# The last batch's normalisations and channel mix, moved from one attention's block into the next one's projections

**Profile.** The page is one execution under the profiler, slowest core; times in us unless marked ns, Lnnn a source line. Parts: engine busy times, 40 slices in busy tenths (PEclk is TensorE's granted clock), DMA queues, the critical chain, the costliest instruction groups (busy, mean ns, idle before and its releaser), DMA issues. The chain is left out here.

```text
span 2571.8 us, 52147 instructions; the slowest of 8 cores (2546.9 to 2571.8 us)
## 1 busy us (share of the span) xinstructions
PE 2122.1 (83%) x17798; PEld 1350.1 (52%) x17798; DVE 1896.8 (74%) x3434; ACT 1787.8 (70%) x3808; POOL 1338.4 (52%) x949
## 2 busy tenths in 40 slices
PE   4889989889998986777777777797899989989856
PEld 1444444444444442444444444375777777777633
DVE  4777777777787773699999999613777777777542
ACT  4888888888898872567666676533787767777613
POOL 5645544445444410588888888410644545444320
PEclk8999999999999997899999999888999999999967
DMA  7999999999999990201011010030323233232200
GB/s 202 317 314 290 297 294 294 291 299 301 292 296 298 295 304 5 50 2 25 20 18 26 10 18 2 22 116 19 99 56 95 57 92 94 55 95 58 58 1 5
DMA packets 205602, 352.43 MB, mean 137 GB/s; under 512 B 27766, under 2 KB 55292, under 8 KB 203580
## 3 DMA queue, kind: packets, MB, share of 16 engines
q1 hardware_dynamic: 204620, 348.44, 46.1%
q10 hardware_dynamic: 720, 0.66, 0.1%
HBM read 161.84 MB, written 142.87 MB: 118 GB/s over the span
## 5 line engine op out<-in xcount | busy, mean ns | idle before, releaser
L667 POOL TENSOR_TENSOR l1a_prob<-l1a_ex,l1a_rec 128x1024 f32<-128x1024 f32 x256 | 514.9, 2012 | 86.5 <-ACT l1a_rec L624 86.5
L1158 DVE CUSTOM_DVE_ANT_0 l0a_ex<-l0a_ring_psum,l0a_rel 128x512 f32<-128x512 f32 x512 | 350.6, 686 | 199.0 <-PE l0a_ring_psum L974 155.8
L1118 ACT ACTIVATE l0a_pc<-l0a_pps_psum 128x640 f32<-128x640 f32 x512 | 354.7, 694 | 90.1 <-PE l0a_pps_psum L963 87.2
L1111 ACT ACTIVATE l0a_ex<-l0a_ex,l0a_ntop 128x512 f32<-128x512 f32 x512 | 366.7, 717 | 42.7 <-DVE l0a_ntop L1158 33.2
L616 ACT ACTIVATE l1a_ex<-l1a_s_psum 128x1024 f32<-128x1024 f32 x256 | 262.2, 1025 | 178.5 <-PE l1a_s_psum L531 178.1
L1165 DVE COPY l0a_et<-l0a_ring_psum 128x512 f32<-128x512 f32 x512 | 352.0, 688 | 5.1 <-PE l0a_ring_psum L981 2.4
L981 PE MATMUL l0a_ring_psum<-model_ident,l0a_ex 128*128 128x128 f32 x2048 | 313.4, 276 | 36.8 <-DVE l0a_ntop L1158 32.9
L884 POOL TENSOR_SCALAR l0a_own_k<-l0a_kk,l0a_marks 128x512 f16<-128x512 f16 x128 | 199.5, 1564 | 244.5 <-PE l0a_ring_psum L974 244.4
L581 DVE TENSOR_REDUCE l1a_top<-l1a_s_psum 128x128 bf16<-128x1024 f32 x256 | 310.9, 1215 | 8.2 <-PE l1a_s_psum L524 8.2
L588 DVE TENSOR_REDUCE l1a_total<-l1a_ex 128x128 f32<-128x1024 f32 x256 | 309.5, 1209 | 1.9 <-ACT l1a_ex L616 1.9
L981 PEld LDWEIGHTS l0a_ring_psum<-model_ident,l0a_ex 128*128 128x128 f32 x2048 | 235.5, 141 | 103.4 <-DVE l0a_ntop L1158 50.7
(11 more groups left out here) (369 smaller groups left out, 4337.9 us busy)
## 6 DMA issues: line engine op xcount, KB each, us to landing
scratch<-l0a_pc SPq DMA_DIRECT2D x512, 272.0 KB, 5.7
l0a_rel<-scratch SPq DMA_DIRECT2D x128, 1024.0 KB, 9.0
l2fw_swapped<-l2fw_raw SPq DMA_DIRECT2D x384, 64.0 KB, 2.0
l2f_vev<-model_xt SPq DMA_DIRECT2D x96, 64.0 KB, 1.9
l2f_wqkv<-in_L_ffn_Wqkv SPq DMA_DIRECT2D x3, 1536.0 KB, 7.8
l2fw_wqkv<-in_L_ffn_Wqkv SPq DMA_DIRECT2D x3, 1536.0 KB, 7.9
l1fw_w<-in_L_ffn_w SPq DMA_DIRECT2D x16, 256.0 KB, 5.4
l2f_vev<-model_xt SPq DMA_DIRECT2D x144, 16.0 KB, 1.8
```

The lines of the kernel that those rows point to most:

```text
L667: nc.gpsimd.tensor_tensor(prob[n % PROBS][:].rearrange("p b q -> p q b"), ex[n % EXS][:], rec[n % EXS][:].rearrange("p (q b) -> p q b", b= ...
L1111: nc.scalar.activation(ex[g % EXS][t][:], ex[g % EXS][t][:], ACT.Exp, scale=-1.0, bias=ntop[:, g % 2, t:t + 1]).then_inc(ex_ready, 1)
L1118: nc.scalar.activation(pc[g % KEPT][:, t, :], p_ps[t % 2][:, first_col:first_col + WIN], ACT.Copy).then_inc(pc_ready, 1)
L1158: nc.vector.tensor_tensor_reduce(ex[g % EXS][t][:], ring[content_place(TB * g + t) % RING][:], rel[g % RINGS][:, t, :], 1.0, 3.0e38, ALU.a ...
```

**Old kernel.**

| what | before |
| --- | --- |
| profiled execution | 2573.8 us |
| its span (slowest core; all cores 2546.9 to 2571.8) | 2571.8 us |
| TensorE matmul busy | 2122.1 us, 83% |
| VectorE busy | 1896.8 us, 74% |
| ScalarE busy | 1787.8 us, 70% |
| GpSimd busy | 1338.4 us, 52% |
| mean granted TensorE clock of this core | 0.953 |

**Computes.**

```python
def _L0_ffn_ref(x, W_r, W_k, W_v, mu_r, mu_k):
    x_prev = jnp.concatenate([jnp.zeros((B, 1, C), x.dtype), x[:, :-1, :]], axis=1)
    xr = mu_r * x + (1.0 - mu_r) * x_prev
    xk = mu_k * x + (1.0 - mu_k) * x_prev
    r = jax.nn.sigmoid(jnp.einsum('btc,dc->btd', xr, W_r))
    k = jnp.einsum('btc,dc->btd', xk, W_k)
    k_act = jnp.square(jax.nn.relu(k))
    return r * jnp.einsum('btc,dc->btd', k_act, W_v)

def _L1_attn_ref(x, w_q, w_k, w_v, W_o):
    q, k, v = x @ w_q, x @ w_k, x @ w_v                    # then split into 16 heads of 8
    scores = jnp.einsum('bhqd,bhkd->bhqk', Q, K)
    attn = jax.nn.softmax(scores / SCALE, axis=0)          # over the batches
    vals = jnp.einsum('bhqk,bhkd->bhqd', attn, V)
    return vals @ W_o                                      # heads merged again

x = _layernorm(x + _L0_attn_ref(x, ...), axis=-1)
x = _layernorm(x + _L0_ffn_ref(x, ...), axis=-1)
x = _layernorm(x + _L1_attn_ref(x, ...), axis=-1)
```

**Patch.** The jobs of batch 7 behind its output product leave the schedule of `l0a`. The weights of the channel mix get tiles that outlive the block, and `l1a` runs the same jobs on batch 7 between its projections of batches 0 to 7: on TensorE the first centring product ahead of batch 0, the variance ahead of batch 1, the four shifted products ahead of 2, the mixed product ahead of 4, the second centring ahead of 5, the second variance ahead of 6. The other engines have their parts at similar places. The jobs write to the PSUM tiles of the attention's output and keep their rows in four tiles of `prob`, all unused at that time. Two lists of small tiles of a later block, `ge` and `hid`, are placed in a spare part of `m.zt`, which frees SBUF.

```diff
--- before.py
+++ after.py
@@ -416,7 +416,7 @@
                                                    in1=m.xt[:, b * S:(b + 1) * S], op0=ALU.add, op1=ALU.add).then_inc(z_ready, 1)
 
 
-def batch_softmax_attention(nc, m, tag, weights):
+def batch_softmax_attention(nc, m, tag, weights, mixing):
 
 
 
@@ -447,6 +447,14 @@
         s_ready, top_ready, shifted, ex_ready, total_ready, ln_ready, rec_ready, prob_ready, pv_ready, v_filled, o_ready = (
             sem(n) for n in ("s_ready", "top_ready", "shifted", "ex_ready", "total_ready", "ln_ready", "rec_ready", "prob_ready",
                              "pv_ready", "v_filled", "o_ready"))
+        mr, mr_prev, mk, mk_prev, mv = mixing
+        cent, dev, gate, ksq = (p[:, 0:HALF, :].rearrange("p b q -> p (b q)") for p in prob)
+        job_ps = [o[:].rearrange("p h q -> p (h q)") for o in o_ps]
+        own = slice((B - 1) * S, B * S)
+        cent_made, cent_ready, square_ready, var_made, log_ready, root_ready, normed_ready, gate_made, relu_made, gate_ready, plain_ready, \
+            relu_ready, ksq_ready, mixed_made, gated_ready = (sem(n) for n in (
+                "cent_made", "cent_ready", "square_ready", "var_made", "log_ready", "root_ready", "normed_ready", "gate_made", "relu_made",
+                "gate_ready", "plain_ready", "relu_ready", "ksq_ready", "mixed_made", "gated_ready"))
         fp_ps = [[s_ps[u][:, i * HALF:(i + 1) * HALF, :] for u in range(2)] for i in range(2)]
         vp_ps = [s_ps[2][:, u * HALF:(u + 1) * HALF, :] for u in range(2)]
         flat = lambda ap: ap.rearrange("p b q -> p (b q)")
@@ -548,8 +556,43 @@
                                                 stop=(n % RUN == RUN - 1), skip_group_check=True)
                     last.then_inc(pv_ready, 1)
 
+                def centre(norm):
+                    if norm == 1:
+                        pe.wait_ge(gated_ready, 1)
+                    last = nc.tensor.matmul(job_ps[0], m.center_w[:], m.xt[:, own], start=True, stop=norm == 0)
+                    if norm == 1:
+                        last = nc.tensor.matmul(job_ps[0], m.center_w[:], gate, start=False, stop=True)
+                    last.then_inc(cent_made, 1)
+
+                def variance(norm):
+                    pe.wait_ge(square_ready, norm + 1)
+                    nc.tensor.matmul(job_ps[1], m.mean_w[:], dev, start=True, stop=True).then_inc(var_made, 1)
+
+                def shifted_product(out, now, before, made):
+                    nc.tensor.matmul(out, now[:], m.xt[:, own], start=True, stop=False)
+                    nc.tensor.matmul(out[:, 1:S], before[:], m.xt[:, own.start:own.stop - 1], start=False, stop=True).then_inc(made, 1)
+
+                def mixed():
+                    pe.wait_ge(ksq_ready, 1)
+                    nc.tensor.matmul(job_ps[1], mv[:], ksq, start=True, stop=True).then_inc(mixed_made, 1)
+
                 pe.wait_ge(weights.loaded, weights.total)
+                centre(0)
                 for b in range(B):
+                    if b == 1:
+                        variance(0)
+                    elif b == 2:
+                        pe.wait_ge(normed_ready, 1)
+                        shifted_product(job_ps[0], mr, mr_prev, gate_made)
+                        shifted_product(job_ps[1], mk, mk_prev, relu_made)
+                    elif b == 4:
+                        mixed()
+                    elif b == 5:
+                        centre(1)
+                    elif b == 6:
+                        variance(1)
+                    elif b == B - 1:
+                        pe.wait_ge(normed_ready, 2)
                     if b >= 2:
                         pe.wait_ge(lo_ready, 2 * (b - 1))
                     for i in range(2):
@@ -588,8 +631,37 @@
                     nc.vector.tensor_reduce(total[n % EXS][:], ex[n % EXS][:], AX.X,
                                             ALU.add).then_inc(total_ready, 1)
 
+                def kept_centre(norm):
+                    dve.wait_ge(cent_made, norm + 1)
+                    nc.vector.tensor_copy(cent, job_ps[0]).then_inc(cent_ready, 1)
+
+                def scaled(norm):
+                    dve.wait_ge(root_ready, norm + 1)
+                    nc.vector.tensor_tensor(m.xt[:, own], cent, dev, ALU.mult).then_inc(normed_ready, 1)
+
+                def softened():
+                    dve.wait_ge(plain_ready, 1)
+                    dve.wait_ge(gate_ready, 2)
+                    nc.vector.tensor_tensor(gate, gate, cent, ALU.max).then_inc(gate_ready, 1)
+
+                def gated():
+                    dve.wait_ge(mixed_made, 1)
+                    dve.wait_ge(gate_ready, 4)
+                    nc.vector.tensor_tensor(gate, job_ps[1], gate, ALU.mult).then_inc(gated_ready, 1)
+
                 nc.vector.tensor_scalar(minus[:], m.ident[:], -1.0, None, ALU.mult)
+                kept_centre(0)
                 for b in range(B):
+                    if b == 2:
+                        scaled(0)
+                    elif b == 3:
+                        softened()
+                    elif b == 5:
+                        gated()
+                    elif b == 6:
+                        kept_centre(1)
+                    elif b == B - 1:
+                        scaled(1)
                     for i, (hi, lo) in enumerate((("q_hi", "q_lo"), ("k_hi", "k_lo"))):
                         dve.wait_ge(hi_ready, 2 * b + i + 1)
                         nc.vector.tensor_tensor(halves[lo][:, b * S:(b + 1) * S], flat(fp_ps[i][b % 2]),
@@ -630,8 +702,47 @@
                         act.wait_ge(gathered[g % 2], HALF * 16 * (g // 2))
                     nc.scalar.activation(og[g % 2][:, :, ts(q, P)], o_ps[run % 2][:, :, 0:P], ACT.Copy).then_inc(o_ready, 1)
 
+                def square(norm):
+                    act.wait_ge(cent_ready, norm + 1)
+                    nc.scalar.activation(dev, cent, ACT.Square).then_inc(square_ready, 1)
+
+                def root(norm):
+                    act.wait_ge(var_made, norm + 1)
+                    nc.scalar.activation(dev, job_ps[1], ACT.Ln, bias=m.eps[:]).then_inc(log_ready, 1)
+                    act.wait_ge(log_ready, norm + 1)
+                    nc.scalar.activation(dev, dev, ACT.Exp, scale=-0.5).then_inc(root_ready, 1)
+
+                def sigmoid_log():
+                    act.wait_ge(gate_made, 1)
+                    nc.scalar.activation(gate, job_ps[0], ACT.Exp, scale=-1.0).then_inc(gate_ready, 1)
+                    nc.scalar.activation(cent, job_ps[0], ACT.Copy, scale=-1.0).then_inc(plain_ready, 1)
+                    act.wait_ge(gate_ready, 1)
+                    nc.scalar.activation(gate, gate, ACT.Ln, bias=1.0).then_inc(gate_ready, 1)
+
+                def rectified():
+                    act.wait_ge(relu_made, 1)
+                    nc.scalar.activation(ksq, job_ps[1], ACT.Relu).then_inc(relu_ready, 1)
+                    act.wait_ge(relu_ready, 1)
+                    nc.scalar.activation(ksq, ksq, ACT.Square).then_inc(ksq_ready, 1)
+
+                def sigmoid():
+                    act.wait_ge(gate_ready, 3)
+                    nc.scalar.activation(gate, gate, ACT.Exp, scale=-1.0).then_inc(gate_ready, 1)
+
                 nc.scalar.preload_act_table_set(LN_EXP)
+                square(0)
                 for b in range(B):
+                    if b == 2:
+                        root(0)
+                    elif b == 3:
+                        sigmoid_log()
+                        rectified()
+                    elif b == 4:
+                        sigmoid()
+                    elif b == 6:
+                        square(1)
+                    elif b == B - 1:
+                        root(1)
                     for i, name in enumerate(("q_hi", "k_hi")):
                         act.wait_ge(made, 2 * b + i + 1)
                         nc.scalar.activation(halves[name][:, b * S:(b + 1) * S], flat(fp_ps[i][b % 2]), ACT.Copy).then_inc(hi_ready, 1)
@@ -729,8 +840,6 @@
 
 FOLLOW = (("cent", 0, 5, 0), ("var", 0, 6, 0), ("gate", 0, 10, 0), ("relu", 0, 10, 2), ("mixed", 0, 13, 0), ("cent", 1, 14, 0),
           ("var", 1, 14, 3))
-FOLLOW_LAST = (("cent", 0, 3, 0), ("var", 0, 4, 0), ("gate", 0, 5, 0), ("relu", 0, 5, 2), ("mixed", 0, 6, 0), ("cent", 1, 7, 0),
-               ("var", 1, 8, 0))
 
 
 def job_part(i, job):
@@ -758,8 +867,8 @@
             steps[i] = [("v", b + 1)]
         if r in (3, 7, 11, 15) and b + 1 < B:
             steps[i].append(("k", b + 1, r // 4))
-    for b in range(B):
-        for kind, norm, r, part in FOLLOW if b + 1 < B else FOLLOW_LAST:
+    for b in range(B - 1):
+        for kind, norm, r, part in FOLLOW:
             steps.setdefault((b + 1) * H + r, []).append((kind, b, norm, part))
     for i in steps:
         steps[i].sort(key=lambda job: job_part(i, job))
@@ -773,7 +882,7 @@
     return steps, {job: n for n, job in enumerate(jobs)}, {operand: n for n, operand in enumerate(operands)}
 
 
```

(13 more changed lines are left out.)

**Predicted.** Where the change acts, a chain and not an engine was taken as the bound: 27.5 us removed, 8.7 + 10.5 = 19.2 added, about 8 gained. From the profiled 2573.8 us this gave 2565, range 2545 to 2660.

**Effect.** The kernel needs nearly the same time, 0.42% less.

The changed kernel takes 2561.43 us (median of 20 runs, 2548.37 to 2689.68), the kernel before 2572.77 us (median of 20). The ratio of the two is 0.9958, with a 95% interval of 0.9939 to 0.9978: about 11 us less, 6 to 16 by the interval. In some executions of either kernel one half of the chip runs at a lower clock and is some per cent slower; the medians are over all executions, the ratio only over the undisturbed ones, so the ratio is the number to go by.

What follows compares the result with a forecast made beforehand.

Steps and rivals of the forecast that it cites:

- The removed chain: End of the first block: last batch's two normalisations and channel mix, run link by link, 27.5 us removed.
- The added cost: Same instructions between the second block's eight projections, a stretch bound by TensorE: 8.7 + 10.5 = 19.2 us added.
- products: Between the projections: ten moved products of 128x512 in f32, 0.87 us each at full clock, hence 8.7 us.
- The waits: Between the projections: TensorE waiting for the moved jobs' links on other engines, 10.5 us in all.
- the root: Each normalisation's root on ScalarE, behind the copy of the values: TensorE waits about 3 us, twice.
- the square: Between the projections: TensorE waits for the square about 2 us, once.
- the gated product: Between the projections: TensorE waits for the gated product about 1 us.
- the squared rectifier: Between the projections, behind four other activations: TensorE waits about 1.5 us.
- The risk that it named: Waits between the projections lower the clock; 29 us of products run at half rate, some 25 us more, 2590 us.

**Why the forecast held, and what it took for the reason.**

The forecast was 2565 us, about 8 us less, and the measured time is 11 us less (6 to 16). The change touches the stretch from the last batch's residual to the first maximum of the second attention. There the two traces show 7.6 us less, 63.35 to 55.75 us (medians of the 8 cores).

**The removed chain: sized nearly right, read wrongly.** The forecast took 27.5 us of chain (the two normalisations and the channel mix of the last batch, link by link) off the end of the first block. On the slowest core it is 27.4; the median of the cores is 26.4 (28.15 less the 1.8 us that remain). But the forecast read all of it as the length of a chain of links, and it is that only in part. Seven of the chain's ten products ran at about half rate on the slowest core (1.8 to 2.1 us where 1.1 is the full clock), the granted clock of the chain being 0.66. With idle products, which nobody reads, in the waits of this chain, and nothing moved, it took 21.2 us at a clock of 1.00. The forecast quoted that 0.66 and gave it no part in the account of the gain.

**The added cost: right.** The forecast was that the moved jobs would cost 19.2 us between the projections, and by leaving them out of the changed kernel they were measured at 18.7 (37.05 us against 55.75). Of them 8.7 were to be products; with the products alone the cost was 9.1. The waits were to be 10.5: by the list of waits of core 0 they are 9.0, by difference 9.65. Twice 3 us for the root was 2.7; 2 for the square was 1.8; 1 for the gated product was 1.1; 1.5 for the squared rectifier was 0.7, which was the one that missed by half.

**Why the number held all the same.** The sum took the old chain as the trace showed it, slow clock included, and priced the moved products at 0.87 us, the full clock. The old chain's 27.4 us were 16.55 of TensorE's work and some 10.9 of waits; 8.7 and 10.5 were put in their place. So nearly the whole forecast gain was the same ten products at a higher clock, and hardly any of it shorter waits, which the forecast did not say. The size is no luck, since both terms were measured near what they were put at; that the clock would be up in the new place was assumed, and only the risk was named.

**The risk that it named did not come.** The strongest way to a slower end was that the waits between the projections would lower the clock. They did not: the granted clock from the second block's start to the first maximum was 0.91 on core 0, where that block had 0.84 before. The clock was the gain and not the risk. Only core 4 lost the clock near the end (2.08 us for the last batch's first projection), and it is 2 us behind the others.

**The main cause.** Most of the measured gain of this stretch comes from TensorE's clock, and next to nothing from work hidden behind work. A pair of kernels shows it. With all the moved jobs in one row ahead of the first projection, so that nothing overlaps, the stretch was 62.15 us and the whole time that of the kernel before (ratio 1.0011, 0.9979 to 1.0043). With the same order and idle products in the chain's waits, which keep TensorE busy, it was 55.75 us, the same median as the changed kernel's, and the granted clock behind the start of the second block was the changed kernel's too (0.91 on core 0). At equal clock the overlap is thus worth nothing that these traces resolve. The likely reason: the projections are bound by TensorE, so a product between them adds its full length, and the engine still stands idle for 9.0 us of waits, since each job's predecessor sits behind the projections' own copies on ScalarE. The waits themselves fit this: on core 0 they are 9.4 us with all jobs in one row and 9.0 us with the jobs between the projections, while TensorE's busy time for the same products falls from 40.03 to 33.77 us.

So 6.4 of the 7.6 us (62.15 to 55.75) are what keeping the clock up gives, without any overlap. The other 1.2 us (63.35 to 62.15) come with the place in the new block, again without overlap. One wait that ends there is in the traces: in the old block all jobs share one PSUM bank, and the third shifted product waited 1.18 us until ScalarE had read the result of the first two; in the new block the two pairs write to different tiles and follow each other at once. That this wait is the 1.2 us was not tried alone.

What the move does is to put enough products between the waits that the clock stays up. For the same 127 matmul instructions TensorE was busy 40.58 us before and 33.77 after on core 0, 6.8 of that core's 9.4 us (39.7 and 34.0 on the median core). Two places give it. In the chain, the idle products alone, without a move, give 5.15 us. At the start of the second block, TensorE stands for 7.1 us before and 5.2 after, on core 0, until the weights have landed, and comes back at half rate (2.07 us for the first product before, 2.08 after). Before, the first batch's projections ran then; now the jobs' first product takes part of it. In the kernel before, the projections as such took 31.6 us on core 0 from the first product to the first maximum; with the jobs first and the waits filled it is 29.9 (1020.12 to 1050.0), and the first projection is already at full clock (1.12 us).

The Trainium skill, "TensorE: Matmul & The Clock Gate", section "What's actually happening", says that TensorE's clock is gated by how busy it was lately, 1.2 GHz idle and 2.4 GHz busy. The traces agree with it here: on core 0 of the kernel before, a product took 2.07 us right behind the wait for the weights and 1.02 us further on in the same row, with no wait between. By that rule a chain with idle waits is paid for twice, and the experiments with the idle products show the second payment as 5.15 us in the old place and 6.4 us (62.15 to 55.75) with the jobs first. Not every row fits the two levels: products of 1.23 us at a granted clock of 0.81 lie between them.

**What stays open.** Of the whole time's 11 us the stretch accounts for 7.6, which lies inside the interval; the other 3 are not shown to be real. In the expert stage, from its first product to the next stage's first, the median core took 100.6 us before and 97.9 after. But the changed kernel without the jobs had 97.6 to 103.1 in the same place, and the kernel before has a core with 97.3. The placement of the `ge` and `hid` tiles, which the change also moves, was not tried alone. From the start of the stage that uses them to the start of the next stage the median core took 686.7 us in the kernel before and 685.35 in it with the filled chain; with the new placement the changed kernel took 681.6, and its variants 683.55 (jobs first), 685.35 (jobs first and filled), 687.6 (products only) and 688.4 (without the jobs), so no effect of the placement stands out. Nor is it explained why all 8 cores of the kernel before with a filled chain ran their later projections at 1.23 us a product, four cores did with the jobs first, and none with the jobs first and filled.

**What to carry to other kernels.**

Before a serial chain is moved between other work, look at its products' durations and its granted clock: what the idle waits cost in rate was a fifth of this chain (5.15 of 26.4 us), and that part came back without a move, by 30 idle products in its waits. Between projections that fill TensorE, the moved jobs were no cheaper than in a row of their own with the waits filled (18.7 us either way): their products added their full time, and their waits stayed. Whether the waits go when the jobs' links on ScalarE are put ahead of the copies there was not tried. Size both, and then test the reason too: a right sum does not show that its mechanism is right.

**What the runs showed of the hardware.**

- The wait for the weights, 5.0 to 7.1 us, was followed by a product at half rate, on every core of the eight profiled executions but one core of one: 2.06 to 2.08 us for 128x512 in f32 where 1.02 to 1.12 is the full clock.
- Half rate stood behind shorter waits too: in the old chain on core 0 TensorE's waits were 0.8 to 2.3 us, and seven of its ten products ran at half rate.
- Products also ran at a rate between the two: in the kernel before with the filled chain, long rows of products took 1.23 us each at a granted clock of 0.81 over the window, 20% above 1.02, with no wait between them.
- Products that nobody reads are not always free. They gave 5.15 us in the chain, and the projections behind it took 2.4 us more; that the one brought the other is not shown.
- The same program on 8 cores of one execution does not see the same clock: with the jobs first, one core needed 57.6 us where the other seven needed 61.9 to 63.9.
